# Image scans whose second visit is added in DRAM by accumulating DMAs

## What was changed

In the first 14 batches nothing changes but the array: the backward results go to the same array as the forward ones of that axis. From batch 14 on, SyncE issues no store; GpSimd issues three accumulating DMAs per batch and axis, two units behind, each after all plain stores of that axis have landed. `y` buffers are released by these. `scan_out` reads two arrays: GpSimd adds one to the skip term, VectorE the other to that.

```diff
                 done(sp, y_ready, (c + 1) * PAIRS + P)
                 sp.dma_start(two_chunks(y_drams[P], P, c), y[P][s][there]).then_inc(stored[P][s], 16)
                 for j in range(2):
-                    sp.dma_start(chunk(y_drams[P + 2], P, c + j, 1), y[P][s][back, j]).then_inc(stored[P][s], 16)
+                    sp.dma_start(chunk(y_drams[P], P, c + j, 1), y[P][s][back, j]).then_inc(stored[P][s], 16)
 
             for batch in range(NBUF - 1):
                 for P in range(PAIRS):
                         load(P, batch + NBUF - 1)
                 if 0 <= batch - AHEAD_AT < NB:
                     ahead.load_block(sp, batch - AHEAD_AT, z_dram, u_dram)
-                for P in range(PAIRS):
-                    store(P, batch)
+                if batch < FIRST:
+                    for P in range(PAIRS):
+                        store(P, batch)
             for P in range(PAIRS):
                 for s in range(2):
-                    sp.wait_ge(stored[P][s], 3 * 16 * (NBATCH // 2))
+                    sp.wait_ge(stored[P][s], 3 * 16 * (FIRST // 2))
+                    sp.wait_ge(added[P][s], 3 * 16 * (FIRST // 2))
             ahead.wait_loads(sp)
 
         @block.gpsimd
...
+            def add_to_first(P, batch):
+                s, c = batch % 2, 2 * batch
+                done(pool, y_ready, (c + 1) * PAIRS + P)
+                for t in range(2):
+                    pool.wait_ge(stored[P][t], 3 * 16 * (FIRST // 2))
+                pool.dma_start(two_chunks(y_drams[P], P, c), y[P][s][there], accum_op=ALU.add).then_inc(added[P][s], 16)
+                for j in range(2):
+                    pool.dma_start(chunk(y_drams[P], P, c + j, 1), y[P][s][back, j], accum_op=ALU.add).then_inc(added[P][s], 16)
 
...
+                P, c = unit(n - ADD_BEHIND)
+                if c % 2 and c // 2 >= FIRST:
+                    add_to_first(P, c // 2)
+            for n in range(UNITS - ADD_BEHIND, UNITS):
+                P, c = unit(n)
+                if c % 2:
+                    add_to_first(P, c // 2)
 
...
-                after(dve, stored[P][s], c // 4 * 3 * 16)
+                after(dve, stored[P][s], min(c // 4, FIRST // 2) * 3 * 16)
+                after(dve, added[P][s], (c // 4 - FIRST // 2) * 3 * 16)
                 dve.tensor_tensor(y[P][s][:, c % 2], yd_ps[:, 0:DI], toff[P][:], ALU.add).then_inc(y_ready[P], 1)
 
             mask_scores(0)
...
-        ys = [S.sb2(f"y{s}", [TOK, NG, DI], NDIR) for s in range(NBUF)]
+        ys = [S.sb2(f"y{s}", [TOK, NG, DI]) for s in range(NBUF)]
...
-                for pair, sem in (ROWS, rows_in), (COLUMNS, columns_in):
-                    for k in pair:
-                        sp.dma_start(ys[s][k][:], at_tokens(y_drams[k], n)).then_inc(sem[s], 16)
+                for k, sem in enumerate((rows_in, columns_in)):
+                    sp.dma_start(ys[s][k][:], at_tokens(y_drams[k], n)).then_inc(sem[s], 16)
                 if n >= STORE_BEHIND:
                     store(n - STORE_BEHIND)
...
             for n in range(N):
                 s = n % NBUF
                 mine = skip[:, n * NG:(n + 1) * NG]
-                pool.wait_ge(rows_in[s], (n // NBUF + 1) * 32)
-                for at, k in enumerate(ROWS):
-                    after(pool, part_sum, n * 2 + at)
-                    pool.tensor_tensor(mine, mine, ys[s][k][:], ALU.add).then_inc(part_sum, 1)
+                pool.wait_ge(rows_in[s], (n // NBUF + 1) * 16)
+                pool.tensor_tensor(mine, mine, ys[s][0][:], ALU.add).then_inc(part_sum, 1)
 
         @block.vector
         def _(dve):
-            def sum_columns(n):
-                dve.wait_ge(columns_in[n % NBUF], (n // NBUF + 1) * 32)
-
+            def sum_both(n):
+                mine = acc[n % NACC]
+                dve.wait_ge(columns_in[n % NBUF], (n // NBUF + 1) * 16)
+                dve.wait_ge(part_sum, n + 1)
                 after(dve, nrm_ready, n - NACC + 1)
-                dve.tensor_tensor(acc[n % NACC][:], *(ys[n % NBUF][k][:] for k in COLUMNS), ALU.add).then_inc(columns_summed, 1)
-
-            def sum_rest(n):
-                mine = acc[n % NACC]
-                dve.wait_ge(columns_summed, n + 1)
-
-                dve.wait_ge(part_sum, (n + 1) * 2)
-                dve.tensor_tensor(mine[:], mine[:], skip[:, n * NG:(n + 1) * NG], ALU.add).then_inc(sum_all, 1)
+                dve.tensor_tensor(mine[:], ys[n % NBUF][1][:], skip[:, n * NG:(n + 1) * NG], ALU.add).then_inc(sum_all, 1)
 
             def moments(n):
                 dve.wait_ge(sum_all, n + 1)
...
-            sum_columns(0)
-            sum_rest(0)
+            sum_both(0)
             for n in range(N):
                 moments(n)
                 if n + 1 < N:
-                    sum_columns(n + 1)
+                    sum_both(n + 1)
                 scales(n)
-                if n + 1 < N:
-                    sum_rest(n + 1)
                 if n:
                     gate(n - 1)
             gate(N - 1)
...
-    ys = [d(f"y{k}", (TOKENS, DI)) for k in range(NDIR)]
+    ys = [d(f"y{k}", (TOKENS, DI)) for k in range(2)]
```

More of the change, by code:

```diff
@@ L1272, in scans @@
         loaded = [S.sem2(f"loaded{P}", NBUF) for P in range(PAIRS)]
-        stored = [S.sem2(f"stored{P}") for P in range(PAIRS)]
+        stored, added = ([S.sem2(f"{n}{P}") for P in range(PAIRS)] for n in ("stored", "added"))
         (w_ready, xdt_ready, turned, diff_ready, e_ready, xdd_ready, m_ready, off_ready, toff_ready, kept_ready,
@@ L1279, in scans @@
         ahead.stage(S)
-        AHEAD_AT, SUM_AT, SKIP_AT, SKIP_EVERY = 6, 3, 27, 3
+        AHEAD_AT, SUM_AT, SKIP_AT, SKIP_EVERY, ADD_BEHIND = 6, 3, 27, 3, 2
         block = ctx.enter_context(nc.Block())
@@ L1319, in two_chunks @@
             return image[:, c:c + 2] if P == 0 else image[c:c + 2].rearrange("w h c -> h w c")
+        there, back = slice(0, SIDE), slice(HALF, HALF + SIDE)
+        FIRST = NBATCH // 2
         @block.sync
         def _(sp):
-            there, back = slice(0, SIDE), slice(HALF, HALF + SIDE)
             values = lambda k, t: slice((k * 2 + t) * NS, (k * 2 + t + 1) * NS)
@@ L1627, in scan_out @@
         rows_in, columns_in = S.sem2("rows_in", NBUF), S.sem2("columns_in", NBUF)
-        part_sum, columns_summed, sum_all, stats_ready, mv_ready, std_ready, inverted, rstd_ready, nrm_ready, turned, aff_ready, g_ready, projected, o_ready = (
-            S.sem(n) for n in ("part_sum", "columns_summed", "sum_all", "stats_ready", "mv_ready", "std_ready", "inverted", "rstd_ready", "nrm_ready", "turned", "aff_ready", "g_ready", "projected", "o_ready"))
+        part_sum, sum_all, stats_ready, mv_ready, std_ready, inverted, rstd_ready, nrm_ready, turned, aff_ready, g_ready, projected, o_ready = (
+            S.sem(n) for n in ("part_sum", "sum_all", "stats_ready", "mv_ready", "std_ready", "inverted", "rstd_ready", "nrm_ready", "turned", "aff_ready", "g_ready", "projected", "o_ready"))
         block = ctx.enter_context(nc.Block())
-        ROWS, COLUMNS = (0, 2), (1, 3)
         at_tokens = lambda dram, n: dram[n * LEN:(n + 1) * LEN].rearrange("(g p) c -> p g c", p=TOK)
```

## The computation

```python
xs = jnp.stack([x0, x1, x0[:, ::-1], x1[:, ::-1]], axis=2)
...
ys = _ssd_chunk_scan(xs_h, dt, A, Bs, Cs, R) + xs_h * Dmat
ys = ys.reshape(B, L, K, d_inner)
y = ys[:, :, 0] + ys[:, ::-1, 2] + unT(ys[:, :, 1]) + unT(ys[:, ::-1, 3])
...
y = (y - mu) / jnp.sqrt(var + 1e-05) * out_norm_g + out_norm_b
y = y * z
return jnp.einsum('bhwd,cd->bhwc', y, out_proj_w)
```

## Baseline

| | |
|---|---|
| time, median of 3 runs | 1219.51 us (1216.54 to 1220.82) |
| profiled execution: its own time, span of the slowest core | 1217.51 us, 1215.7 us |
| spans of the 8 cores | 1202.5 to 1215.7 us |
| busy over the span: PE, DVE, POOL, ACT | 84%, 61%, 51%, 42% |
| scans, 700 to 1000 us: PE, DVE, POOL | 100%, 83%, 86% busy, granted clock 1.00 |
| `scan_out`, 1120 to 1180 us: DMA share, GB/s | 1.08, 241 to 265 |
| `scan_out`, 1160 to 1180 us: PE, DVE, POOL | 15.65, 19.51, 19.34 of 20 us |
| `scan_out`, from one shift (L1713) to the next in the chain of waits | 5.99 us |
| loads of `scan_out`, first and last issue; issue to landing, median | 1109.7 us, 1180.9 us; 13.1 us |

### Its profile

How to read it: one execution, slowest core, us unless ns; L and a number is a source line. 1 busy time by engine, 2 the same in 40 slices (tenths; PEclk the granted TensorE clock), 3 DMA queues, 4 the chain that set the end, 5 groups by cost and what they waited for, 6 DMA issues and landing times. The chain is left out here.

```text
span 1215.7 us, 29068 instructions; the slowest of 8 cores (1202.5 to 1215.7 us)
## 1 busy us (share of the span) xinstructions
PE 1025.8 (84%) x11254; PEld 837.5 (69%) x11254; DVE 737.2 (61%) x1344; ACT 507.2 (42%) x1251; POOL 616.0 (51%) x530
## 2 busy tenths in 40 slices
PE   2499995777869978998539999999999999993687
PEld 1377775777868846877527777777777777772455
DVE  2522210021136628889938888888888888884895
ACT  2244442433433237787713333333333333331554
POOL 2300000000013047644259787988888888882794
PEclk9999997888878978998859999999999999997799
DMA  8366787888521011545674445777544344425993
GB/s 185 92 185 188 182 203 164 189 186 184 127 52 34 1 46 46 155 134 167 179 195 104 114 122 151 194 202 183 143 106 110 106 116 120 115 57 133 241 263 103
DMA packets 153258, 169.46 MB, mean 139 GB/s; under 512 B 78337, under 2 KB 136865, under 8 KB 151186
## 3 DMA queue, kind: packets, MB, share of 16 engines
q1 hardware_dynamic: 152978, 167.37, 54.3%
q10 hardware_dynamic: 144, 0.23, 0.1%
HBM read 106.82 MB, written 67.95 MB: 144 GB/s over the span
## 5 line engine op out<-in xcount | busy, mean ns | idle before, releaser
L1511 ACT ACTIVATE sc_e<-sc_ps_diff 128x672 f32<-128x672 f32 x112 | 81.9, 731 | 289.0 <-PE sc_ps_diff L1433 289.0
L1464 PEld LDWEIGHTS sc_ps_yd<-sc_xdt,sc_m 64*56 64x56 f32 x5376 | 148.1, 128 | 61.6 <-issue 61.6
L1385 POOL TENSOR_TENSOR sc_w_high<-sc_u,sc_masks 128x672 fp32r<-128x672 f32 x112 | 147.0, 1312 | 58.6 <-PE sc_ps_diff L1433 55.6
L1464 PE MATMUL sc_ps_yd<-sc_xdt,sc_m 64*56 64x32 f32 x5376 | 160.6, 214 | 0.0
L1385 POOL TENSOR_TENSOR sc_w_low<-sc_u,sc_masks 128x672 fp32r<-128x672 f32 x112 | 146.9, 1312 | 0.0
L108 POOL TENSOR_TENSOR mo_gl<-space,mo_gh 96x1344 fp32r<-96x1344 f32 x1 | 4.4, 4391 | 247.1 <-ACT mo_gh L690 247.1
L648 DVE TENSOR_TENSOR space<-tp_ps_tp,space 96x448 f32<-96x448 f32 x42 | 23.5, 613 | 154.0 <-PE tp_ps_tp L615 153.3
L1586 DVE TENSOR_TENSOR sc_y<-sc_ps_yd,sc_toff 128x384 f32<-128x384 f32 x112 | 62.5, 558 | 71.5 <-PE sc_ps_yd L1464 71.4
L638 ACT COPY tp_o<-tp_ps_op 56x896 f32<-56x896 f32 x36 | 59.4, 1651 | 105.5 <-PE tp_ps_op L605 105.5
L1447 PE MATMUL sc_ps_off<-sc_state,sc_bct 128*128 128x384 f32 x224 | 100.6, 531 | 0.0
L1564 DVE TENSOR_TENSOR sc_m<-sc_e,sc_ps_misc 128x672 f32<-128x672 f32 x112 | 95.7, 855 | 2.0 <-ACT sc_e L1511 1.6
(11 more groups left out here) (222 smaller groups left out, 2640.5 us busy)
## 6 DMA issues: line engine op xcount, KB each, us to landing
so_y<-y SPq DMA_DIRECT2D x56, 336.0 KB, 13.1
sc_u<-u SPq DMA_DIRECT2D x56, 224.0 KB
sc_u<-u SPq DMA_DIRECT2D x112, 112.0 KB
y<-sc_y SPq DMA_DIRECT2D x56, 168.0 KB
y<-sc_y SPq DMA_DIRECT2D x112, 84.0 KB
u<-space SPq DMA_DIRECT2D x16, 448.0 KB, 5.7
toeplitz<-tables SPq DMA_DIRECT2D x56, 126.0 KB
gated_w<-pr_xo SPq DMA_DIRECT2D x56, 126.0 KB
```

What stands on the lines that cost most here:

```text
L1385: ins = pool.tensor_tensor(part[P][:], per_head(record(n, r), SIDE), seen.unsqueeze(1).to_broadcast([128, HEADS, SIDE]), ALU.mult)
L1464: ins = pe.matmul(yd_ps[half * HALF:half * HALF + SIDE, cols], m_[P][rows, h], xdt[P][rows, cols], start=True, stop=True)
L1511: act.activation(e[P][:].rearrange("p (t h) q -> p t (h q)", t=2), diff_ps[:, :, 0:HH * SIDE], ACT.Exp).then_inc(e_ready[P], 1)
```

## Timing with the edit

The edit cost 1.8% of the run time.

The changed kernel took 1242.28 us, the median of 4 runs, against 1218.98 us before: a ratio of 1.0179, with a 95% interval of 1.0146 to 1.0213, so about 22 us slower.

What follows compares the result with a forecast made beforehand. TensorE bounds the scans until GpSimd's issues make GpSimd set the pace; VectorE paces the last stage. 1219.5 + 53 - 20 + 2 = 1254 us; predicted 1252 us, range 1199 to 1300.

Steps and rivals of the forecast that it cites:

- Who sets the pace: Scans: TensorE sets the order; GpSimd sets the pace instead once each issue costs it more than 0.26 us.
- The price of an issue: GpSimd in the scans' second half: 0.45 us as lower bound, from SyncE's two issues in 0.90 us; 0.9 us likely.
- the likely case: Second half of the scans: 0.9 us an issue, 3.8 us more per four units, 53 us for fourteen such groups.
- The free time of GpSimd: Scans: GpSimd works 3.79 us of a 4.18 us unit, so 0.39 us is free, 1.6 us in four units.
- The last stage: After the scans: VectorE's pace of 5.99 us an iteration eases by 1.3 to 1.8 us over 14 iterations; 20 us gained.
- The shift: Last stage, VectorE: the tiny shift of 1.103 us looks stretched by GpSimd's traffic and may shrink.
- The pause: Drain of the last accumulating transfers: by guess, gives back 2 us of the gain.
- +53 - 20 + 2: Whole kernel: 53 us lost in the scans, 20 us gained in the last stage, 2 us for the drain.
- The way to a faster kernel: Scans: an issue holds GpSimd at most 0.26 us or runs beside its arithmetic; about 1201 us; chance of faster 0.31.

## Review

### Why the kernel became slower, and where the prediction held

The main cause: the 84 accumulating transfers cost GpSimd 0.91 us each, measured from the end of one instruction to the end of the next, and GpSimd had only 32.4 us to spare in that half of the scans. 78 of them, six for each of 13 pairs of batches, come before the last unit. With 13 x 5.45 = 70.8 us more to do, GpSimd became the engine that the scans wait for, and their second half grew from 231.9 to 267.7 us. With the low part of the decay differences left out, which relieves GpSimd of 71 us, and all 84 transfers kept, that half took 231.9 us again on all cores; with 28 transfers instead of 84, too. So the traffic and the release of the buffers cost nothing once GpSimd has the time.

- **Who sets the pace.** It was forecast that GpSimd would pass TensorE. It did: TensorE waited for it for 19.1 us and VectorE for 5.9 us where before GpSimd had waited for 32.4 us. Right.
- **The price of an issue.** 0.9 us was taken as the likely case, twice SyncE's 0.45 us, and 0.91 us was measured. That it came out so close was luck: no row for GpSimd stood under it, and half of it would have been as well founded. Plain transfers from the same queue cost 0.565 us. The Trainium skill's page DMA: Bandwidth & Descriptors (SWDGE vs HWDGE vs iDMA) has GpSimd's cores compute these descriptors; the trace agrees that the time is GpSimd's.
- **The free time of GpSimd: the step that failed.** It was put at 1.6 us in four units, 22.4 us for the 56 units. It was 32.4 us. Two slips made it small. The unit was taken as 280 / 67 = 4.18 us from a count in a window, where the exponentials come every 4.217 us. And the mean durations of 1.312 and 0.832 us overlap: from end to end it is 1.265 and 0.785 us. The row of GpSimd's differences that it was worked out from had the answer beside it, 35.6 us of idle time in 67 units, which is 0.53 us a unit in place of 0.39 us; so had the waits view, 29.1 + 3.3 us. With 32.4 us, and without the last six transfers, which no unit waits for, the sum is 38 us in place of 53 us; 35.8 us were measured.
- **The last stage.** 20 us were forecast, 23.1 us gained; with this part alone the stage took 82.0 us against 105.6 us. VectorE was named as the engine that sets the pace and is freed, TensorE as the next. That held for the second part of the stage: from 1160 to 1180 us of the changed kernel, with a DMA share of 1.01, VectorE was still busy for 19.13 of 20 us and one shift followed the other in 5.0 to 5.2 us, not 5.99 us. The shift, which was said to be stretched by GpSimd's traffic and might shrink, did: before and after, with count and duration in ns (lowest, median, highest),

```profile
L1713 DVE SCALAR_TENSOR_TENSOR so_shift<-so_mv,so_rstd x14: 160/1572/1581, 1125.9 to 1201.7; 112x2 f32<-112x2 f32 x14
```

```profile
L1724 DVE SCALAR_TENSOR_TENSOR so_shift<-so_mv,so_rstd x14: 160/161/1714, 1163.7 to 1221.6; 112x2 f32<-112x2 f32 x14
```

The five long ones that are left each began while GpSimd was adding to the skip term. TensorE's work had been put at 4.7 us an iteration from a stretch at a granted clock of 0.91; at full clock the chain of waits of the changed kernel shows it at 4.05 us, in this view of start, duration, engine, tile and line:

```profile
1212.76 0.72 PE so_ps_t L1750 x6
...
1216.81 0.72 PE so_ps_t L1750 x6
...
1220.86 0.73 PE so_ps_t L1750 x6
```

- **The pause.** The end of the last accumulating transfers was guessed to cost 2 us. The pause between the scans and the last stage grew by 6.6 us, of which 5.5 us also come with plain transfers from GpSimd: its closing DRAIN ends 6.9 us behind its last transfer, well after the data has landed.
- **Together.** Forecast +53 - 20 + 2 = +35 us, measured +35.8 - 23.1 + 6.6 = +19.3 us by stages and about 22 us by the ratio. The direction and the range held, and the mechanism; the loss in the scans was mis-sized by 17 us, and the two smaller misses, 3 us more gain and 5 us more pause, nearly cancelled. The sum gave 1254 us; why 1252 us was then predicted is not said.
- **The way to a faster kernel** that was named was an issue that holds GpSimd for no more than the 0.26 us that were thought free. By the waits, 32.4 / 78 = 0.42 us were free for each issue (no run has a price near it). Plain transfers from GpSimd, 0.565 us, were over both; with them, which leaves the sums of the second visit out, the kernel still came out at 0.9945 of before, as the last stage's gain of 23 us is larger than 11.7 + 5.5 us. So an issue need not fit into the free time for the change to pay.

### What to carry to other kernels

Moving a transfer to an engine that computes spends that engine's time: multiply the issues by their price, and set them against the waits of that engine in the waits view, not against a share of busy time or against sums of durations. On GpSimd, reckon by ends. The two halves of such a change are best timed apart: here one was worth 23 us and the other cost 42 us, and a third of the transfers added nothing to the scans and 1.9 us to the pause.

### What the runs showed of the hardware

- **GpSimd's records with DMAs among them.** A start runs ahead, and durations grow by about 1 us with every burst of three accumulating transfers (4.12 us at 909.47, 5.17 us at 914.60 for the same multiplication of 1.3 us), and fall back when GpSimd has to wait. With plain transfers they stay at 1.30 to 1.33 us. The Trainium skill's page Perfetto Trace Analysis (DMA Instruction, SWDGE) says that the end in the profile is when the last of the descriptor-writing cores is done, and that there is no start marker. Nothing in the scans waits for such an end, so the trace can't confirm it directly; the ends of the multiplications between the transfers are real, as three instructions that waited for them began 0.02 to 0.05 us after them.
- **Accumulating costs the issuing engine more than a plain transfer of the same shape**, 0.91 against 0.565 us on average; an accumulating one of 56 partitions and one line takes 0.86 us, a plain one 0.52 us. With VectorE and TensorE idle, two accumulating ones took 1.73 us, as in the scans.
- **A DRAIN behind transfers that GpSimd issued.** It ended 6.9 us behind three of them, accumulating or plain, and 3.9 us behind one, and with three 3.3 to 4.9 us after SyncE's waits for the landings were over.
- **The clock after a gap.** Stretches of 2 us of the changed kernel, columns as above:

```profile
915.00:917.00 2.00, 2.00 (x32) 1.19 (x32) 1.32 (x2) 1.18 (x7) 2.00 (x7) 1.00 0.94 99
917.00:919.00 2.00, 1.07 (x30) 0.90 (x26) 1.64 (x5) 0.00 (x0) 2.00 (x7) 1.00 0.80 142
919.00:921.00 2.00, 1.18 (x4) 1.18 (x5) 0.55 (x1) 0.00 (x0) 2.00 (x6) 0.65 0.76 215
921.00:923.00 2.00, 2.00 (x15) 1.52 (x14) 0.85 (x1) 1.62 (x7) 2.00 (x6) 0.50 0.02 3
923.00:925.00 2.00, 2.00 (x47) 1.33 (x47) 1.11 (x2) 0.03 (x1) 2.00 (x6) 1.00 0.12 15
```

TensorE was waiting for GpSimd, 1.75 us in all, when the granted clock went from 1.00 (2.4 GHz) to 0.50 (1.2 GHz); from 923 us on it was back at 1.00. Seven such stretches, 30.7 us in all, fell into the second half of the scans on this core. The sum by GpSimd's ends has no term for them and is not below what was measured, so nothing here shows that they added to the time; no run takes them away alone.
